# Denominator products of an attention placed directly behind its value products

**Profiler page.** How to read it: one execution, slowest core, us unless ns; L and a number is a source line. 1 busy time by engine, 2 the same in 40 slices (tenths; PEclk the granted TensorE clock), 3 DMA queues, 4 the chain that set the end, 5 groups by cost and what they waited for, 6 DMA issues and landing times. The chain is left out here.

```text
span 2844.6 us, 38871 instructions
## 1 busy us (share of the span) xinstructions
PE 2535.8 (89%) x14508; PEld 1239.4 (44%) x14508; DVE 1882.1 (66%) x3081; ACT 1409.3 (50%) x1575; POOL 263.1 (9%) x248
## 2 busy tenths in 40 slices
PE   5885999999999999999885999797864998899998
PEld 3664222222222222222243555464542776566665
DVE  2564788888888888888636999454733665334663
ACT  1332999999999999999601111103300221223211
POOL 1211000000000000000020000022022311622000
PEclk9987999999999999999997999878976999999999
DMA  1113000000020000000102110000020000100000
GB/s 41 60 37 118 9 12 13 9 9 8 8 68 9 8 8 9 8 9 1 42 22 100 49 44 15 1 1 5 1 68 8 4 2 4 4 2 3 8 23 30
DMA packets 55106, 62.41 MB, mean 22 GB/s; under 512 B 19234, under 2 KB 45090, under 8 KB 54434
## 3 DMA queue, kind: packets, MB, share of 16 engines
q1 hardware_dynamic: 50594, 59.23, 6.3%
q0 software_dynamic: 4352, 1.06, 0.8%
HBM read 42.99 MB, written 17.27 MB: 21 GB/s over the span
## 5 line engine op out<-in xcount | busy, mean ns | idle before, releaser
L621 ACT ACTIVATE program_residual<-attention_s_ps,attention_neg_bound 128x1024 f32<-128x1024 f32 x684 | 712.9, 1117 | 37.2 <-PE attention_s_ps L539 20.6
L539 PE MATMUL attention_s_ps<-attention_q_stack,k_stacks 128*128 128x512 f16 x2048 | 521.6, 383 | 32.2 <-DMA attention_q_stack<-qk_scratch 23.8
L539 PEld LDWEIGHTS attention_s_ps<-attention_q_stack,k_stacks 128*128 128x128 f16 x2048 | 158.6, 98 | 514.9 <-ACT program_residual L621 241.7
L621 ACT ACTIVATE attention_probs<-attention_s_ps,attention_neg_bound 128x1024 f32<-128x1024 f32 x340 | 357.1, 1117 | 18.5 <-PE attention_s_ps L539 10.2
L551 PE MATMUL attention_o_ps<-program_residual,v_all 128*32 128x512 f32 x2736 | 329.0, 598 | 0.0
L645 DVE TENSOR_TENSOR attention_quad_sums<-attention_half_sums 128x1024 f32<-128x1024 f32 x256 | 313.6, 1225 | 8.8
L638 DVE TENSOR_TENSOR attention_half_sums<-program_residual 128x1024 f32<-128x1024 f32 x172 | 204.3, 1219 | 50.4 <-ACT program_residual L621 50.4
L638 DVE TENSOR_TENSOR attention_half_sums<-attention_probs,program_residual 128x1024 f32<-128x1024 f32 x172 | 204.3, 1219 | 43.7 <-ACT program_residual L621 43.7
L638 DVE TENSOR_TENSOR attention_half_sums<-program_residual,attention_probs 128x1024 f32<-128x1024 f32 x168 | 199.5, 1218 | 42.3 <-ACT attention_probs L621 42.3
L551 PE MATMUL attention_o_ps<-attention_probs,v_all 128*32 128x512 f32 x1360 | 163.5, 598 | 0.0
L2559 PE MATMUL dense_hidden_ps<-graph_normed,experts_w_sb 128*128 128x512 f32 x320 | 152.8, 602 | 10.3 <-ACT dense_hidden L2585 9.0
(11 more groups left out here) (449 smaller groups left out, 3350.7 us busy)
## 6 DMA issues: line engine op xcount, KB each, us to landing
k_stacks<-qk_scratch SPq DMA_DIRECT2D x64, 128.0 KB, 2.8
attention_q_stack<-qk_scratch SPq DMA_DIRECT2D x64, 128.0 KB, 2.8
expert_raw<-in_edges SPq DMA_DIRECT2D x16, 512.0 KB, 4.9
qkv_x_in<-in_x SPq DMA_DIRECT2D x8, 512.0 KB, 4.6
qk_scratch<-qkv_k_parts SPq DMA_DIRECT2D x32, 128.0 KB, 2.0
program_residual<-in_x SPq DMA_DIRECT2D x1, 4096.0 KB, 12.9
keys_scratch<-expert_key_chunk SPq DMA_DIRECT2D x8, 512.0 KB, 3.0
experts_w_sb<-in_ew SPq DMA_DIRECT2D x2, 2048.0 KB, 11.7
```

What stands on the lines that cost most here:

```text
L539: mm = nc.tensor.matmul(s_ps[:, n % AHEAD, i], kst[:, j, t * P:(t + 1) * P], qst[:, G % 2, j], start=True, stop=True)
L621: nc.scalar.activation(slot(n), s_ps[:, n % AHEAD], ACT.Exp, bias=nbias[:, h:h + 1], scale=1.0 / (QS * KS)).then_inc(exp_done, 1)
```

**Starting point.**

| what | value |
|---|---|
| time, median of 3 runs | 2849.59 us (2838.98 to 2851.15) |
| the profiled execution's own time | 2846.36 us |
| its span | 2844.6 us |
| TensorE busy | 2535.8 us (89% of the span) |
| VectorE busy | 1882.1 us (66%) |
| ScalarE busy | 1409.3 us (50%) |
| in a stretch of the attention, 600 to 700 us: TensorE, VectorE, ScalarE busy | 99.60, 85.25, 95.71 us of 100 |
| granted TensorE clock in that stretch | 1.00 (2.4 GHz) |
| score matmuls, L539 | 2048, 521.6 us |
| exponentials, L621 | 684 and 340, 712.9 and 357.1 us, 1117 ns each |
| value products, L551 | 2736 and 1360, 329.0 and 163.5 us |
| denominator products, L562 | 1024, 136.9 us |

**Task.**

```python
q = _l2norm(q)                      # (1, 8, 4096, 32)
k = _l2norm(k)
attn = jnp.einsum('bhsd,bhtd->bhst', q, k) * temperature[None]
attn = jax.nn.softmax(attn, axis=-1)
out = jnp.einsum('bhst,bhtd->bhsd', attn, v)
out = out.transpose(0, 2, 1, 3).reshape(b, c, h, w)
out = jnp.einsum('oc,bchw->bohw', w_proj, out)
```

**Patch.**

`dens` is called directly behind `values(B, 0)` of step 4 instead of in step 7 of the same block. In the third block of a group (w = 2), which calls it twice, the first call moves from step 3 to step 4 too. In the second block (w = 1) there is no call, as before. The number of matmuls, the buffers and the programs of the other engines stay as they were.

```diff
                 if u == 2 and w == 1 and G:
                     pick_dens(G - 1)
-                if u == 3 and w == 2:
-                    dens(B - 2)
                 if u == 4:
                     values(B, 0)
+                    if w == 2:
+                        dens(B - 2)
+                    if w != 1 and B:
+                        dens(B - 1)
                 if u == 6 and w == 1 and G:
                     turn(G - 1)
-                if u == 7 and w != 1 and B:
-                    dens(B - 1)
```

**After the run.** Change in run time: +3.2%.

| | before | after |
|---|---|---|
| median, us | 2844.28 (4 runs, 2833.80 to 2851.15) | 2937.65 (4 runs, 2931.30 to 2940.61) |
| span of the profiled execution, us | 2844.6 | 2929.6 |
| idle time of ScalarE before exponentials that the profile puts down to score matmuls (two tiles), 300 to 1400 us | 20.6 + 9.7 us | 82.4 + 41.5 us |
| idle time of TensorE before score matmuls that the profile puts down to exponentials (two tiles), 300 to 1400 us | 4.7 + 2.0 us | 54.8 + 26.6 us |
| TensorE, VectorE, ScalarE busy in the five stretches 400:500, 600:700, ... 1200:1300, mean share | 99.4, 84.8, 94.8% | 92.6, 78.2, 87.6% |

The changed kernel is slower: ratio 1.032, 95% interval 1.0298 to 1.0343.

What follows compares the result with a forecast made beforehand. TensorE sets the attention's pace, ScalarE just behind; the new block is 3.35 + 1.86 + 1.40 + 1.86 + 0.86 = 9.33 us, 0.84 more. With the third block's loss that adds 90 us over 16 groups: 2940 us, 2905 to 2960.

Steps and rivals of the forecast that it cites:

- the fourth and fifth pair: In the five-pair score run: three buffers make these wait for its first and second exponentials, the second ending at 2.76 us.
- A common block: Six of each group's eight attention blocks: 8.49 us before, 9.33 us after the change, 0.84 us more.
- The length of the run of five pairs: First score to value products, no denominators between: 3.35 us, read from a run the kernel before has once in eight blocks.
- The saved switches: Fewer changes between 128-wide scores and 32-wide products on TensorE: 0.27 us a block, 8.22 us if nothing waited.
- the other way that the forecast named: Score runs: ScalarE starts its first exponential at once, 0.27 us saved in 112 blocks, 2819 us; chance of over 0.5% faster 0.07.
- The third block: Third of each group's eight attention blocks, with two denominator sets: loses about 0.6 us.
- the second block: Second of each group's eight attention blocks, with no denominator set: stays unchanged.
- The sum: Over the attention's blocks: 5.6 us more a group, 90 us over 16 groups.

**Why the prediction was right.**

The forecast was 2940 us, 2905 to 2960; the kernel took 2937.65 us, against 2844.28 before. The rise was put at 90 us and measured 93.4 (+3.3%). That the total came within 2.4 us is in part luck, as the forecast started from 2849.59 us, the median of three runs, and a fourth brought it to 2844.28.

- **The main cause.** With the denominators moved away from step 7, five pairs of scores stand in one run. Scores have three buffers, so, as forecast, the fourth and fifth pair need the first and second exponential of the same run, and ScalarE, out of scores during the 2.71 us of value and denominator products, begins only 0.64 us behind the first pair. The fifth pair starts 2.82 us behind the first instead of 4 x 0.43 = 1.7. A common block (six of a group's eight) went from 8.48 to 9.32 us, forecast at 8.49 and 9.33. In the kernel before, the denominators filled this very wait: with 112 of its 128 denominator sets left out it still took 0.9988 of its time (0.9969 to 1.0007). With exponentials of half the width, the changed kernel lost nothing any more (2833.07 us, against 2835.95 of the kernel before with the same exponentials). Moved to the value products, the denominators cost their full time there, and the wait that they had covered comes back empty.
- **What sets the price is the second exponential.** With the denominators moved one step earlier, behind two pairs of the run, the kernel took 1.0003 of its time (0.9987 to 1.0019); moved two steps, so that they stand behind the first pair and push the second exponential back, 1.0192 (1.0149 to 1.0235), with a block of 9.00 us. Neither the neighbourhood of the value products nor a wait for VectorE's sums is needed for the loss: the second of these kernels had neither.
- **The length of the run of five pairs** was taken from one that the kernel before has in each group's second block, 3.35 us. The forecast said that no denominators stand in it, and passed over four transposes that do, behind its second pair. The length held for the bare run all the same (3.35 us), since the transposes lie in the wait for the second exponential: in both runs the fifth pair starts 2.82 us behind the first, just after the 2.76 us at which the forecast had that exponential end.
- **The saved switches are real, and hidden.** The forecast put them at 0.27 us a block, with a slip in the sum: 5 x 0.43 + 0.12 is 2.27 and not 2.25, which gives 0.25. It bears only on the other way that the forecast named, in which ScalarE keeps up and the kernel takes 2819 us. With exponentials cut to an eighth of their width (seven eighths of them left out), no run waits any more, the changed kernel's block takes 8.23 us, 0.25 less than 8.48, and the kernel 2806.73 us. So that way exists, but it needs exponentials that this kernel does not have. The Trainium skill, "TensorEngine Tiling (Array Packing)", section "Key Properties", says that changing the tiling mode drains TensorE; the trace agrees so far as two changes between 128-wide and 32-wide products fewer a block are worth 0.25 us, some 0.12 each.
- **The third block** of a group, with two denominator sets, was put at +0.6 us, without a working, and measured +0.60 (9.58 to 10.18); **the second block**, with none, was put at no change and measured 9.27 us in both (717.04 to 726.31 before, 826.90 to 836.17 after).
- **The sum.** 6 x 0.84 + 0.6 = 5.6 us a group and 90 us in all was forecast; the medians differ by 93.4 us, the spans by 85.0 us. The spans are those of single executions (2846.36 and 2931.30 us, the second the fastest of its kernel), and the runs scatter by 17 us before and 9 after.
- **Not foreseen:** VectorE waits 1.30 us in each third block for the late first denominator set to free its buffer (20.8 us in all). It adds nothing to the end, as the block took what the forecast gave it without that wait.

What was expected of one later run was wrong: half-wide exponentials were to bring the changed kernel to 2800 us and brought it to 2833.07. Two exponentials of 0.69 us one behind another take 1.27 us, and with the 0.64 us ahead of them they still end later than the fifth pair could start. Its mechanism held, and its size was off by the remaining wait of 0.25 us a block.

**What to carry to other kernels.**

Before joining matmuls to save switches, ask what their old place was covering: a small product between producer matmuls that have few buffers can be free, because TensorE would wait there for the consumer. Count for each run of producer matmuls when the consumer frees the buffer of its k-th tile; if filler has to stand anywhere, it belongs behind the tile whose consumer is on that chain, and no sooner. And busy shares alone do not tell what a change of order does: at 99% for TensorE and 95% for ScalarE, halving ScalarE's work shortened no common block, while moving one small product took seven points off both.

**What the runs showed of the hardware.**

An exponential over 128 x 1024 follows the one before it in 1.00 us while a single one lasts 1.117 us (four in 4.13 us), and, where ScalarE is idle, it starts 0.64 us behind the start of the score pair that it reads (814.86 - 814.22); the score pair that waits for its buffer starts some 0.05 us after it ends. Half as wide, one lasts 0.69 us (four in 2.42 us), an eighth as wide 0.37 us: a third of the time for an eighth of the elements. A change between 128-wide float16 and 32-wide float32 matmuls costs TensorE about 0.12 us (two fewer, 8.48 to 8.23 us a block). On the way in it goes with the 32-wide shape and not with the float32 type: before the change two score pairs ahead of 128-wide float32 transposes take 723.83 - 722.96 = 0.87 us, ahead of 32-wide value products 744.37 - 743.40 = 0.97. Four float32 denominator matmuls take 0.87 us where no change stands around them: in the changed kernel two sets in a row take 843.00 - 841.16 = 1.84 us from their start to that of the scores, one set 814.22 - 813.25 = 0.97.
